# Mixture of experts: the first product written transposed from copied weights, loops unrolled, two PSUM banks for turned tokens and for outputs

## The edit

- The first product is computed with the weights as the stationary operand, 128 hidden units at a time, so it comes out turned (hidden units on the partitions) and the four transposes fall away. Its bias is then one value per partition and goes into the GELU, as four activations of 128x128.
- The expert's W1 and bias (516 numbers per partition) are first copied by VectorE from the resident weights to one of three buffers with a fixed address.
- VectorE, not ScalarE, copies the turned tokens, ahead of the copy of the weights. The add of the first bias on VectorE is gone.
- Turned tokens alternate between PSUM banks 5 and 7, outputs between 4 and 6.
- The tile loops of all engines are unrolled over all 156 tiles, across the blocks; VectorE and TensorE load four experts' numbers at a time. Mixing of blocks 0 and 1 is placed at tiles 72 and 114 onwards, one row tile per expert tile.
- b1 is loaded by 8 small transfers early on; its broadcast to all partitions is gone.

The diff, cut to its core:

```diff
+W1C = F + J
+MIX_AT = (72, 114)
...
-            def copy_x(tg, v, first):
-                act.wait_ge(x_turned, tg + 1)
-                if not first:
-
-                    act.wait_ge(up_done, tg - 2)
-                nc.scalar.copy(x_T[:, v, :], ps[:, 7, 0:D]).then_inc(x_copied, 1)
-
-            def gelu_of(tg, v, first):
-                act.wait_ge(turned, tg + 1)
-                if not first:
-                    act.wait_ge(down_done, tg - 2)
-                nc.scalar.activation(h_T[:, v, :], ps[:, 3 + v, :], ACT.Gelu).then_inc(gelu_done, 1)
...
+            def gelu_of(tg):
+                v = tg % U
+                act.wait_ge(up_done, tg + 1)
+                if tg >= U:
+                    act.wait_ge(down_done, tg - U + 1)
+                for j in range(J):
+                    last = nc.scalar.activation(h_T[:, v, j * P:(j + 1) * P], ps[:, v, j * P:(j + 1) * P], ACT.Gelu,
+                                                bias=w1s[:, v, F + j:F + j + 1])
+                last.then_inc(gelu_done, 1)
...
+        def load_experts(eng, regs, at, known):
+
+            n = min(len(regs), TOTAL - at)
+            eng.wait_ge(experts_known, block_of(at + n - 1) + 1)
+            eng.load(regs[0:n], expert[0:1, at:at + n])
+            known.update({at + k: eng.snap(regs[k], min_val=0, max_val=E - 1) for k in range(n)})
...
-            def add_bias(tg, v, e, first):
-                dve.wait_ge(up_done, tg + 1)
-                if not first:
-                    dve.wait_ge(turned, tg - 2)
-                nc.vector.tensor_tensor(h_pre[:, v, :], ps[:, v, :], b1e[:, bass.ds(e * F, F)],
-                                        ALU.add).then_inc(biased, 1)
...
+            def stage_w1(tg):
+                if tg % PER_LOAD == 0:
+                    load_experts(dve, e_regs, tg, known)
+                if tg >= U:
+
+                    dve.wait_ge(gelu_done, tg - U + 1)
+                nc.vector.tensor_copy(w1s[:, tg % U, :],
+                                      w1e[:, bass.ds(known[tg] * W1C, W1C)]).then_inc(w1_staged, 1)
+
+            def copy_x(tg):
+                dve.wait_ge(x_turned, tg + 1)
+                if tg >= U:
+
+                    dve.wait_ge(up_done, tg - U + 1)
+                nc.vector.tensor_copy(x_T[:, tg % U, :], ps[:, 5 + 2 * (tg % 2), 0:D]).then_inc(x_copied, 1)
...
+            copy_x(0)
+            stage_w1(0)
+            for tg in range(TOTAL + 2):
+                if tg + 1 < TOTAL:
+                    copy_x(tg + 1)
+                    stage_w1(tg + 1)
+                if tg >= 2:
+                    finish_rows(tg - 2)
+                for n in range(2):
+                    g = tg - MIX_AT[n]
+                    if g == 0:
+                        dve.wait_ge(picked_done[n], 16 * TOP * SIZES[n])
+                    if 0 <= g < SIZES[n]:
+                        mix(n, g, 0)
+                    if 1 <= g <= SIZES[n]:
+                        mix(n, g - 1, 1)
...
-            def turn_h(tg, v, first):
-                pe.wait_ge(biased, tg + 1)
-                if not first:
-                    pe.wait_ge(gelu_done, tg - 2)
                 for j in range(J):
-                    last = nc.tensor.transpose(ps[:, 3 + v, j * P:(j + 1) * P],
-                                               h_pre[:, v, j * P:(j + 1) * P], ident[:, :])
-                last.then_inc(turned, 1)
-
-            def down(tg, v, e, first):
+                    last = nc.tensor.matmul(ps[:, v, j * P:(j + 1) * P], w1s[:, v, j * P:(j + 1) * P],
+                                            x_T[:, v, :], start=True, stop=True)
+                last.then_inc(up_done, 1)
+
+            def down(tg):
+                v = tg % U
+                if tg % PER_LOAD == 0:
+                    load_experts(pe, e_regs, tg, known)
                 pe.wait_ge(gelu_done, tg + 1)
-                if not first:
-                    pe.wait_ge(y_done, tg)
+                if tg >= 2:
+                    pe.wait_ge(y_done, tg - 1)
                 for j in range(J):
-                    last = nc.tensor.matmul(ps[:, 6, 0:D], h_T[:, v, j * P:(j + 1) * P],
-                                            w2e[:, bass.ds(e * F + j * D, D)],
+                    last = nc.tensor.matmul(ps[:, 4 + 2 * (tg % 2), 0:D], h_T[:, v, j * P:(j + 1) * P],
+                                            w2e[:, bass.ds(known[tg] * F + j * D, D)],
                                             start=(j == 0), stop=(j == J - 1))
                 last.then_inc(down_done, 1)
...
+            turn_x(0)
+            for tg in range(TOTAL + 2):
+                if tg + 1 < TOTAL:
+                    turn_x(tg + 1)
+                if tg < TOTAL:
+                    up(tg)
+                if tg >= 2:
+                    down(tg - 2)
```

More of the change, by code:

```diff
@@ L52 @@
 U = 3
-ROUNDS = [n // U for n in SLOTS]
+BASE = [sum(SLOTS[:n]) for n in range(SB + 1)]
+TOTAL = BASE[SB]
 PER_LOAD = 4
-TABLE = max(SLOTS) + 2 * U - 1
+W1C = F + J
+MIX_AT = (72, 114)
 AGG_1 = 0
@@ L90 @@
 assert E * GROUPS == P and E * (2 * GROUPS - 1) <= BANK
-assert FIRST[SB] == TILES and all(n % U == 0 and (n // U - 3) % PER_LOAD == 0 and n // U > 3 for n in SLOTS)
+assert FIRST[SB] == TILES
 def build(nc, x, adj, bias_in, bias_out, gate_w_in, gate_b_in, gate_w_out, gate_b_out, loop_gate,
@@ L118, in of_hid @@
             return hid[:, at - n:at]
-        w1e = of_hid(E * F)
+        w1e = of_hid(E * W1C)
         w2e = of_hid(E * F)
-        b1e = of_hid(E * F)
         b2e = of_hid(E * D)
-        h_pre = of_hid(U * F).rearrange("p (u f) -> p u f", u=U)
+        w1s = of_hid(U * W1C).rearrange("p (u f) -> p u f", u=U)
+        sorting = of_hid(3 * F).rearrange("p (u f) -> p u f", u=3)
         h_T = of_hid(U * F).rearrange("p (u f) -> p u f", u=U)
@@ L200, in build @@
         tile_no = sb("tile_no", [1, max(SLOTS)])
-        expert = sb("expert", [1, SB, TABLE], I32)
+        expert = sb("expert", [1, TOTAL], I32)
+        b1T = sb("b1T", [P, E, J])
         ps = ctx.enter_context(nc.psum_tensor("ps", [P, 8, BANK], F32))
@@ L207, in build @@
         mk = [h_T[:, k, :].rearrange("p (g e) -> p g e", e=E) for k in range(3)]
-        run = [h_pre[:, 0, :], h_pre[:, 1, :]]
-        run_table = h_pre[:, 2, :].rearrange("p (t e) -> p t e", e=E)
+        run = [sorting[:, 0, :], sorting[:, 1, :]]
+        run_table = sorting[:, 2, :].rearrange("p (t e) -> p t e", e=E)
         ld_x = [sem(f"ld_x{n}") for n in range(8)]
@@ L227, in build @@
         x_copied = sem("x_copied")
+        ld_b1 = sem("ld_b1")
+        w1_staged = sem("w1_staged")
         up_done = sem("up_done")
-        biased = sem("biased")
-        turned = sem("turned")
         gelu_done = sem("gelu_done")
@@ L315, in build, with block_of @@
         block = ctx.enter_context(nc.Block())
+        def block_of(tg):
+            return max(n for n in range(SB) if BASE[n] <= tg)
         def store_rows(eng, q):
@@ L333, in _ @@
                 sp.dma_start(bp[k:k + 1, :], blp[0:1, k, :]).then_inc(ld_bp, 16)
+            for e in range(E):
+                sp.dma_start(b1T[:, e, :], mb1[e].rearrange("(j p) -> p j", p=P),
+                             allow_slow_non_contiguous=True).then_inc(ld_b1, 16)
             sp.wait_ge(zeros_set, 1)
@@ L345, in _ @@
             for e in range(E):
-                sp.dma_start(w1e[:, e * F:(e + 1) * F], mW1[e]).then_inc(ld_moe, 16)
+                sp.dma_start(w1e[:, e * W1C:e * W1C + F], mW1[e]).then_inc(ld_moe, 16)
             for e in range(E):
@@ L349, in _ @@
                              mW2[e].rearrange("(j p) d -> p j d", p=P)).then_inc(ld_moe, 16)
-            sp.dma_start(b1e, mb1.rearrange("(a e) f -> a (e f)", a=1).to_broadcast([P, E * F])).then_inc(ld_moe, 16)
             sp.dma_start(b2e, mb2.rearrange("(a e) d -> a (e d)", a=1).to_broadcast([P, E * D])).then_inc(ld_moe, 16)
[L353 to L384, removed]
+            def load(tg):
+                n, v = block_of(tg), tg % U
+                if tg == BASE[n]:
+                    sp.wait_ge(scattered[n], 16 * TOP * SIZES[n])
+                if tg >= U:
+                    sp.wait_ge(x_turned, tg - U + 1)
+                t = tg - BASE[n]
+                sp.dma_start(x_in[:, v, :], x_slots[n][t * P:(t + 1) * P, :]).then_inc(x_loaded[v], 16)
@@ L385, in _, with store_y @@
+            def store_y(tg):
+                n, v = block_of(tg), tg % U
+                t = tg - BASE[n]
+                sp.wait_ge(y_done, tg + 1)
+                sp.dma_start(y_slots[n][t * P:(t + 1) * P, :], y_out[:, v, :]).then_inc(y_stored[v], 16)
+            for tg in range(U):
+                load(tg)
+            for tg in range(TOTAL + 2):
+                if tg + U < TOTAL:
+                    load(tg + U)
+                if tg >= 2:
+                    store_y(tg - 2)
             for q in range(STORED_EARLY, GROUPS):
@@ L447, in _ @@
                 for u in range(U):
```

(169 more changed lines are left out.)

10 lines of the change are left out of this document (2 added, 8 removed).

## The program it belongs to

```python
gate_logits = xf @ Wg + bg
top_w, top_i = jax.lax.top_k(gate_logits, TOP_K)
top_w = jax.nn.softmax(top_w, axis=-1)
w_dense = jnp.sum(jax.nn.one_hot(top_i, E, dtype=xf.dtype) * top_w[..., None], axis=1)
for e in range(E):
    h = jax.nn.gelu(xf @ W1[e] + b1[e], approximate=False)
    out = out + w_dense[:, e:e + 1] * (h @ W2[e] + b2[e])
x = x + out
```

## Baseline

| what | us |
| --- | --- |
| median of 3 runs (lowest to highest) | 1304.97 (1302.19 to 1304.99) |
| the profiled execution, its own time | 1305.85 |
| its span | 1303.8 |
| TensorE matmul busy, share of the span | 972.3 (75%) |
| VectorE busy | 729.7 (56%) |
| ScalarE busy | 435.6 (33%) |
| GpSimd busy | 298.3 (23%) |
| first expert tile turned, at | 829.8 |
| TensorE busy and granted clock, 900 to 960 us | 57.2 of 60, 1.00 |
| the same, 1080 to 1140 us | 51.3 of 60, 0.91 |
| one bias add on VectorE (128x512), L1176 | 0.69 |
| one output add on VectorE (128x128), L1183 | 0.29 |
| one copy of turned tokens on ScalarE, L634 | 0.27 |
| one GELU on ScalarE (128x512), L640 | 0.60 |
| one mix on VectorE, L1192 | 0.35 |
| from one gather on GpSimd to the next, L451 | 1.25 |

### Profiler output for the unedited kernel

One profiled execution on the slowest core, in us unless ns is written; L12 is line 12 of the kernel. 1 busy time (PEld: TensorE's weight loads), 2 busy tenths in 40 slices (PEclk: granted clock), 3 DMA queues, 4 the chain that ended last, 5 costly groups with the idle time before them and its releaser, 6 DMA issues.

```text
span 1303.8 us, 26846 instructions
## 1 busy us (share of the span) xinstructions
PE 972.3 (75%) x8347; PEld 701.1 (54%) x8348; DVE 729.7 (56%) x2743; ACT 435.6 (33%) x1663; POOL 298.3 (23%) x292
## 2 busy tenths in 40 slices
PE   0830899988878977875597855498999988888960
PEld 0310677766656655554464333365777666666640
DVE  5889466655646655544754898632333334455325
ACT  1710423224522225322356543132333332233320
POOL 1057000000000000000000003677772076000676
PEclk9975655655555555555598968698999999899995
DMA  6000240000000000000000240232332233111443
GB/s 166 1 0 0 116 200 2 2 2 2 2 2 2 2 2 2 2 2 1 2 0 1 74 136 19 67 102 92 102 102 75 57 92 95 42 46 51 118 128 95
DMA packets 81517, 65.23 MB, mean 50 GB/s; under 512 B 12675, under 2 KB 75014, under 8 KB 80518
## 3 DMA queue, kind: packets, MB, share of 16 engines
q1 hardware_dynamic: 65440, 44.33, 11.1%
q0 software_dynamic: 8192, 16.79, 4.5%
q10 hardware_dynamic: 7782, 2.77, 0.9%
HBM read 30.82 MB, written 33.03 MB: 49 GB/s over the span
## 4 chain that ended last, share of the span: by engine, by line
PE 50%; DVE 18%; ACT 10%; issue 9%; POOL 9%; DVEq 2%; DMA 1%; SPq 1%; ACTq 0%; POOLq 0%
PE ps L1399 11%; PE ps L1566 7%; PE ps L1549 7%; PE ps L1340 5%; DVE ps L949 4%; PE ps L1557 4%; POOL x_slots L439 4%; DVE h_hi L954 3%; ACT keep_i L567 3%; ACT ps L576 3%; POOL nrm L451 3%; POOL cols L451 2%; PE ps L1470 2%; PE ps L1447 2%; PE ps L1461 2%
## 5 line engine op out<-in xcount | busy, mean ns | idle before, releaser
L439 POOL DMA_INDIRECT x_slots<-nrm,slot x128 | 124.0, 968 | 723.1 <-DVE slot L1130 684.7
L1176 DVE TENSOR_TENSOR hid<-ps,hid 128x512 f32<-128x512 f32 x156 | 107.8, 691 | 159.8 <-PE ps L1549 103.0
L1399 PE MATMUL ps<-h_hi,Vp 128*128 128x32 f16 x2295 | 108.4, 190 | 90.3 <-DVE h_hi L954 90.1
L1566 PE MATMUL ps<-hid 128*128 x1248 | 168.5, 279 | 2.9 <-DVE y_out L1183 2.9
L1549 PE MATMUL ps<-hid,x_T 128*128 x312 | 170.4, 630 | 0.1
L1399 PEld LDWEIGHTS ps<-h_hi,Vp 128*128 128x128 bf16 x2295 | 83.4, 106 | 146.9 <-DVE h_hi L954 145.0
L1566 PEld LDWEIGHTS ps<-hid 128*128 128x128 f32 x1248 | 154.9, 195 | 3.7 <-issue 3.7
L640 ACT ACTIVATE hid<-ps 128x512 f32<-128x512 f32 x156 | 93.1, 597 | 188.1 <-PE ps L1557 188.1
L1340 PE MATMUL ps<-cols,Ux 128*128 128x128 f32 x384 | 149.6, 492 | 0.0
L949 DVE TENSOR_TENSOR_SCAN ps<-keep_i,g_hc 128x64 f32<-128x64 f32 x256 | 76.8, 300 | 126.6 <-ACT g_hc L570 124.4
L1557 PEld LDWEIGHTS ps<-ident,hid 128*128 128x128 f32 x624 | 78.0, 145 | 99.8 <-issue 69.3
(11 more groups left out here) (215 smaller groups left out, 1456.7 us busy)
## 6 DMA issues: line engine op xcount, KB each, us to landing
x_in<-x_slots SPq DMA_DIRECT2D x156, 64.0 KB
y_slots<-y_out SPq DMA_DIRECT2D x156, 64.0 KB
x_slots<-hid SPq DMA_DIRECT2D x6, 1344.0 KB, 13.0
rows<-x SPq DMA_DIRECT2D x8, 512.0 KB, 10.1
hid<-L_ffn_W SPq DMA_DIRECT2D x16, 256.0 KB, 5.2
out<-rows SPq DMA_DIRECT2D x10, 256.0 KB
hid<-L_ffn_b SPq DMA_DIRECT2D x1, 2048.0 KB, 9.7
x_slots<-nrm,slot POOLq DMA_INDIRECT x128, 2.2
```

What stands on the lines that cost most here:

```text
L439: nc.gpsimd.indirect_dma_start(x_slots[n], bass.IndirectOffsetOnAxis(ap=slot[:, k, g:g + 1], axis=0), nrm[:, g, :], None).then_inc(scatter ...
L1176: nc.vector.tensor_tensor(h_pre[:, v, :], ps[:, v, :], b1e[:, bass.ds(e * F, F)], ALU.add).then_inc(biased, 1)
L1399: mm = nc.tensor.matmul(ps[:, bank0 + k, col:col + B], Vp[:, part, k * P:(k + 1) * P], h[:, :], start=False, stop=True, skip_group_check=True)
L1566: last = nc.tensor.matmul(ps[:, 6, 0:D], h_T[:, v, j * P:(j + 1) * P], w2e[:, bass.ds(e * F + j * D, D)], start=(j == 0), stop=(j == J - 1))
```

## Timing with the edit

Change in run time: -5.7%.

| | median us (lowest to highest) | ratio to before, 95% interval |
| --- | --- | --- |
| before, beside the changed kernel | 1304.49 (1302.19 to 1304.99, 4 runs) | |
| changed | 1230.05 (1228.74 to 1230.99, 4 runs) | 0.9432 [0.9415, 0.9448] |

A forecast was written before the change was run, and what follows sets the result against it. The prediction took TensorE's pace over the 114 tiles of blocks 1 and 2, framed by two unchanged GpSimd chains, to bound the kernel: 893 + 114 x 2.17 + 97 = 1237 us, range 1208 to 1268.

The forecast's parts named there:

- The frame: Expert stage: only 114 tiles of blocks 1 and 2 count, between token arrival at about 893 us and a 97 us tail.
- TensorE's own time a tile: Expert tiles on TensorE: 2.30 us undisturbed, estimated at 1.87 us without the transposes, first product costing about 0.89.
- The other engines have room: Expert tiles: VectorE under 2 us with its added copies, ScalarE's four short GELUs some 1.1 us, both below TensorE.
- 0.69 was the bound: VectorE's copy of the expert's weights: 0.69 us at most, as the bias add it replaces.
- the other 0.45 us of today's mean is largely register loads: Old expert tiles: mean 2.75 us against 2.30 undisturbed, the difference put down largely to register loads on VectorE and TensorE.
- TensorE's idle time of 1.49 us: Old kernel's chain: TensorE's wait every twelve tiles, taken as a register load of 1.49 us.
- VectorE's 1.36 us: Old kernel's chain: VectorE's wait every three tiles, taken as a register load of 1.36 us.
- will show most of its own: Changed expert tiles: TensorE's register load every four tiles stays mostly visible, 0.3 us a tile, while VectorE should hide its load.
- the sum: Whole kernel: 893 + 114 x 2.17 + 97 = 1237 us.
- neither chain is touched: GpSimd chains before and behind the tiles stay unchanged: block 1's scatter at about 893 us, final gathers to end 97 us.
- the pace of 2.17 us a tile: Tiles of blocks 1 and 2: estimated 1.87 us on TensorE plus 0.3 us of its visible register load.

## Review

### Why the prediction was right, and where it was not

Main cause of the measured outcome. Before, TensorE set the pace of the experts' tiles, at 2.30 us a tile where it was undisturbed and 2.63 us in the mean; the changed kernel runs at 1.99. The change takes the four transposes off it and takes away the stalls of the loops. Each was measured by itself. Unrolling the loops over all tiles and blocks alone, with all stages as before and four experts' numbers a load, brought 35.5 us (1303.1 to 1267.6 us). Putting four transposes a tile back on TensorE in the changed kernel cost 39.5 us (1230.1 to 1269.6 us), which lands within 2 us of the kernel that is only unrolled. The two together are 75.0 us, for a measured gain of 74.4.

- **The frame held.** The prediction took only the 114 tiles of blocks 1 and 2 to count, between the arrival of block 1's tokens (893 us) and the storing of block 2's outputs. Block 1's tokens were in at 893.3 us again, and the whole gain, 79 us, lay between those two marks.
- **TensorE's own time a tile held.** 1.87 us was estimated; the timeline shows 1.90, and with four buffers for the loaded tokens the kernel ran at 1.91.
- **The other engines have room, and this held.** The copy of the weights took 0.42 us (0.69 was the bound), that of the tokens 0.28, the four GELUs 1.14. With the token copy back on ScalarE and one bank each for turned tokens and outputs the time was the same, 1228.7 us.
- **Failed: "the other 0.45 us of today's mean is largely register loads".** This is what a tile took in the mean of the old kernel (2.75 us) beyond its undisturbed 2.30. Three things were in it. About 0.1 us was no loss at all: some 10 us on the way from the first arrival to the last store are the first and last tile going through the stages, and dividing by 114 spread them over all. The loads in their old grouping and places were worth 10.5 us in straight code, 0.09 us a tile. The largest part, 25 us or 0.22 us a tile, came only with the loops. TensorE's idle time of 1.49 us, every twelve tiles, had been read as a register load; in straight code the same load of fourteen numbers left it idle for 0.76 us. And the 1.49 was one of the four short waits, those of block 1. The four of block 2, in the same chain, were 3.29 to 3.46 us long; after the first of them the granted clock was 0.61 over a tile and the second product took 1.91 us in place of 1.06. These four heads cost 22.8 us in all, some 18 more than four such loads in straight code. VectorE's 1.36 us, the other wait that was read as a load, reached TensorE in eight tiles only, with 4.8 us in all.
- **Failed: TensorE "will show most of its own" load of the experts' numbers, 0.3 us a tile.** It showed none of it. With four times as many loads the kernel took 1226.4 us, no more than the 1230.1 us with four a load. This was the largest error of the sum, 34 us too long. The Trainium skill, page "Advanced Engine Details and Errata", section "Engine Queue Depths", gives TensorE a queue of 64 instructions and VectorE one of 8. The traces fit that: VectorE shows 0.3 us at its loads (7.5 us in 23 waits) and TensorE nothing with four numbers a load. They also show a limit, since fourteen numbers at once did leave TensorE idle for 0.76 us. The depths themselves no run here shows, and why the load was hidden was not tested further.
- **Missed: the wait for token loads.** 0.08 us a tile, 8 to 9 us in all. At 1.9 us a tile the load, which SyncE issues only behind the wait for an output, comes too late for three buffers; with four the kernel took 1220.6 us. The Trainium skill, page "DMA: Bandwidth & Descriptors", section "Anatomy of one DMA — SWDGE (gpsimd) path", says that the DMA engines do not wait on semaphores; any such wait is made on the issuing sequencer before dispatch. The section is on the DMAs of GpSimd, and these loads are SyncE's. The trace agrees for SyncE's queue too: each load of tokens is issued 0.36 to 0.41 us behind the store that waits for an output.
- **Failed: "neither chain is touched".** Of the two chains of GpSimd work that frame the tiles, the one behind them got longer. From the store of block 2's outputs to the end it took 101.3 us and not 97.2. One gather by GpSimd took 11.51 us where 0.94 is usual; the kernel before had two such, of 4.94 and 3.89 us. That is 3.6 us of the 4. In the old kernel the mixes of block 2 are two runs of 25, first all of the first outputs and then all of the second; the changed kernel alternates between the two in a single run of 50. The held gather ended 0.82 us after that run.

The sum came out 7 us too long, 1237 against 1230.1, because these errors offset each other: 34 us too much for register loads on TensorE, against the time of the first and last tile left out of the estimated pace (some 10 us), 8 to 9 us of token loads, 4 us of tail, and 3 us from 1.87 against 1.90 (34 - 10 - 9 - 4 - 3 = 8). That these nearly cancel is luck: the pace of 2.17 us a tile was forecast for a reason that did not hold, and the kernel ran at 1.99.

What stays open: what in the loops costs the 25 us, and why a head of block 2 costs three times as much as one of block 1. The branch, the instructions that work out addresses from the counter, the fetching of instructions, the break between two blocks (3.3 us) and the mixes' places all went together and were not tried apart. The profile's DMA queues for instructions moved no packet while TensorE stood idle at the eight heads, so the trace shows no fetch of instructions in these stretches. The Trainium skill, page "Advanced Engine Details and Errata", section "Control Flow Timing", gives a compare-and-branch some 108 ns; that alone is far below the 3.3 us seen at a head in block 2.

### What to carry to other kernels

Where an engine sets the pace, first compare its undisturbed cycle in the timeline with the mean: the difference is what unrolling or rearranging can give, and the instructions removed are a separate term. Take the time through the first and last stages out before dividing by the number of tiles. When a pipeline gets faster, look again at every prefetch whose depth was just enough: here three buffers were enough at 2.3 us a tile and no longer at 1.9. And read every instance of a wait in the chain before giving it one size: here one kind of wait was 1.3 to 1.5 us in one block and 3.3 to 3.5 in the next.

### What the runs showed of the hardware

- A gather by GpSimd can be held as long as VectorE works without a pause. In the kernel before, VectorE mixed block 2 in two runs of 25 instructions, and one gather in each run took 4.94 and 3.89 us where 0.94 is usual (start us, us, engine, line, operation):

```profile
1272.68 6.65 DVE L1192 SCALAR_TENSOR_TENSOR rows<-cols,tmp,rows 128x128 f32<-128x128 f32 x25 [10.60 <-DMA nrm<-y_slots,slot]
1279.37 6.66 DVE L1192 SCALAR_TENSOR_TENSOR rows<-nrm,tmp,rows 128x128 f32<-128x128 f32 x25
```

```profile
1275.21 4.94 POOL L451 DMA_INDIRECT nrm<-y_slots,slot  x1 [0.30 <-issue]
1282.95 3.89 POOL L451 DMA_INDIRECT cols<-y_slots,slot  x1 [0.30 <-issue]
```

Within a run the instructions overlap (one starts every 0.27 us and takes 0.35), and between the two runs is a gap of 0.04 us. In the changed kernel it is one run of 50, and one gather of 11.51 us (1197.09 to 1208.60). The first and the last row of that run:

```profile
1194.57 0.61 DVE L1174 SCALAR_TENSOR_TENSOR rows<-cols,tmp,rows 128x128 f32<-128x128 f32 x2 [27.39 <-DMA nrm<-y_slots,slot]
...
1207.17 0.61 DVE L1174 SCALAR_TENSOR_TENSOR rows<-nrm,tmp,rows 128x128 f32<-128x128 f32 x2
```

The six other kernels with unrolled loops have the same gather of 11.5 us, at different times. All nine held gathers of the eight kernels ended 0.81 to 0.83 us after the last mix of their run. Not every gather beside the mixes is held: the one at 1195.74 took 1.04 us. That VectorE's mixes hold it is read from these times; no run moved the mixes. It is on the path, some 10 us of the tail, so mixing block 2 with pauses, or after the gathers of block 3, is worth a trial.
- The first product in four parts of 128 columns, each with its own weights, takes 0.89 us, as much as the single one of 512 columns with one set (0.86 us, from 1100.49 to 1101.35 in the kernel before).
- Eight loads that scatter b1 over the partitions in single numbers (2 KB each) take 2.4 us each in the median, and cost nothing that the runs show: block 1's tokens were in at 893.3 us with them and at 893.1 without.
